# Expert weights in 13 pieces, block copies moved to VectorE, and new step orders in an eight-core gated delta rule and expert kernel

## The chip, the cores and the metric

The kernel runs on all 8 cores of one Trainium2 chip. Every core runs the same program on its own share of the data, and no core talks to another. The metric is the device time in microseconds (us) of the slowest core; lower is better. The median of 3 runs of the kernel before is 551.37 us (551.28 to 554.26).

## The reference

Input x has 4 sequences of 512 tokens with 256 features. It is normalised, goes through a gated delta rule attention with 16 heads of 128, and through a feed-forward part with 8 routed experts and a shared one; the two results are multiplied and added to x.

```python
def step(Sst, inp):                       # once per token, per head
    qt, kt, vt, gt, bt = inp
    Sst = Sst * jnp.exp(gt)[..., :, None]
    err = vt - jnp.einsum('bhk,bhkv->bhv', kt, Sst)
    Sst = Sst + bt[..., None, None] * kt[..., :, None] * err[..., None, :]
    ot = jnp.einsum('bhk,bhkv->bhv', qt, Sst)
    return (Sst, ot)
...
xn = _layernorm(x, axis=-1)
s = attn(xn)       # q,k,v projections, l2norm, causal 4-tap convolution, silu, delta rule, rms norm, gate, Wo
g = _silu(ffn(xn)) # top 2 of 8 experts (176 wide) and a shared expert (352 wide), silu(g)*u, down
x = x + s * g
```

All arrays are float32. The projection weights are Wq, Wk, Wv (256 x 2048), Wo (2048 x 256) and the expert weights gate, up (256 x 1760) and down (1760 x 256).

## The kernel before

**Tiling.** A core handles 512 tokens (4 tiles of 128) of one sequence and gives out the last 256. The recurrence is done in tiles of 128 tokens: for each tile the matrix of key products is built and a triangular system is inverted by doubling: levels 0 to 4 inside blocks of 32, level 5 (NEXT) joins pairs of blocks, level 6 (TOP) joins the two halves of 64. Per head the levels take three kinds of steps on TensorE. `pairs.l` forms the products of keys and queries (into pair_p; the operands are 128 rows by 32 or 64 columns), `x.l` multiplies by the inverse so far (into solve_p; 32x32, at the top 64x64), and `update.l` multiplies again. ScalarE copies results out (`keep.l`, `x.l`), VectorE applies decays (`decay_kb.l`, `decay_kq.l`), writes the update into T and transposes it (`flip.l`).

**The inverse's diagonal.** The blocks of 32 of the inverse (T) and of its transpose (U_blocks) must also stand on the diagonals of larger zeroed matrices, T_half (64x64) and U (128x128). Before, GpSimd writes T_half (step spread_t, line 461: two multiplications by a 0/1 mask of_block, over 64 partitions), SyncE copies the first two blocks of U by DMA (spread_u) and ScalarE the last two (spread_late, line 993).

**After the inverse** come, tile by tile, the err, state, rest and out steps (back_p and o_p), which carry the state. Beside all this stand the projections of later heads (q_proj L513, k_proj L538, v_proj L553, f_proj L531, gate_proj L568, each 128x128 with up to 512 columns), their norms (q_sum, k_sum) and convolutions (`conv` on VectorE, line 1129), the transposes turn_v and turn_kb (L562, L587), and a part of the expert work (the chunk steps, heads 16 to 18 of the count).

**The order.** Each engine has a table of step names (PE_ORDER, ACT_ORDER, DVE_ORDER, POOL_ORDER, SP_ORDER). `run` walks it once per slot; an entry `name.i@a` is done for head slot + a. So the tables set the order of the work on every engine by hand, and semaphores set the waits between engines. The slots start at -3; two of them (OPENING) come before the routing of the experts, the rest (HEADS) behind it. Steps of up to four heads are mixed in a slot. The step query_pairs (L577) is done once per head, and I use its starts to mark heads.

**Loads.** SyncE issues all transfers on one queue. In `load(n)`, once a slot, it sends the weights of head n (512 KB) and the beta rows (256 KB), and in the slots of n = 2, 3, 4 and 5 one whole expert array each: gate_w (1760 KB), up_w (1760 KB), down_w (1664 KB) and its last rows (96 KB). With n = 15 it sends Wo (2048 KB). Then come the copies for U and AqT. The last stage, `experts`, does the remaining chunks and the two output products for each half of the tokens (y).

Of the kernel before, what the change touches and what calls it, by code (L numbers as in the profile page):

```python
# [12 lines left out]
P = 128  # L13
# [26 lines left out]
TURNS_LEFT = 3  # L40
EARLY_CHUNKS = TURN * TURNS_LEFT
# [9 lines left out]
    query_pairs@1 q_proj@2 err.0@0 pairs.0@1 f_proj@2 pairs.1@1 state.0@0 k_proj.1@2 rest.1@0 x.1@1  # L51
    pairs.2@1 chunk_weight.0@1 err.1@0 q_sum@2 chunk_weight.1@1 update.1@1 state.1@0 chunk_weight.2@1
    pairs.3@1 x.2@1 rest.2@0 k_sum@2 chunk_gate.0@2 err.2@0 update.2@1 pairs.4@1 state.2@0 x.3@1 out.2@0
    rest.3@0 update.3@1 err.3@0 v_proj.0@2 chunk_up.0@2 x.4@1 out.3@0 pairs.5@1 v_proj.1@2 chunk_gate.1@2
    out_sum@0 update.4@1 chunk_gate.2@2 x.5@1 pairs.6@1 update.5@1 chunk_up.1@2 k_proj.0@3 turn_kb@1
    x.6@1 chunk_up.2@2 gate_proj@2 turn_v@2 update.6@1"""
ACT_ORDER = """
    query_top@0 keep_next@0 silu_k@1 spread_late@0 kb_tok@0 x.6@0 silu_q@1 silu_v@1 solved@0 ln_set@1
    err.0@0 chunk_silu@1 q_square@2 f_abs@2 keep.1@1 f_relu@2 f_exp@2 k_square@2 x.1@1 err.1@0 keep.2@1
    f_square@2 q_norm@2 keep.3@1 f_large@2 x.2@1 f_log@2 err.2@0 k_norm@2 keep.4@1 x.3@1 tap.0@2 err.3@0  # L60
    tap.1@2 decay@2 out_square@0 keep.5@1 query_next@1 x.4@1 tap.2@2 out_norm@0 x.5@1 silu_set@2
    keep_top@1"""
DVE_ORDER = """
    decay_kb.0@1 query_diag@1 start_early@1 start_late@1 keep_queries.0@1 u0@1 flip.0@1 decay_kb.1@1
    state.0@0 chunk_prod.1@1 decay_kq.1@1 keep_queries.1@1 rest.1@0 decay_kb.2@1 decay_kq.2@1
    chunk_prod.2@1 keep_queries.2@1 update.1@1 chunk_hidden.0@1 state.1@0 flip.1@1 decay_kb.3@1 q_norm@2
    rest.2@0 keep_queries.3@1 decay_kq.3@1 series@2 update.2@1 chunk_hidden.1@1 decay_kb.4@1 state.2@0
    flip.2@1 f_pick@2 rest.3@0 chunk_hidden.2@1 k_norm@2 keep_queries.4@1 update.3@1 conv.0.1@2
    decay_kq.4@1 conv.0.2@2 conv.1.1@2 flip.3@1 decay_kb.5@1 decay_kq.5@1 update.4@1 conv.1.2@2 flip.4@1
    conv.1.3@2 conv.2.1@2 decay_kb.6@1 conv.2.2@2 conv.0.3@2 conv.2.3@2 out_norm@0 gate@0 decay_kq.6@1  # L70
    chunk_prod.0@2"""
POOL_ORDER = """
    keys_beta@1 f_sum@2 spread_t@1 tree@2"""
# [20 lines left out]
def gated_delta_moe(nc, x, wh, head_params, wb, wfa, wga, a_log, rms_scale, wo,  # L94
# [3 lines left out]
    with top:  # L98
# [26 lines left out]
def attention(nc, sb, pb, sem, k, ctx, x, wh, head_params, wb, wfa, wga, a_log, rms_scale, wr_t, ident_d,  # L125
              masks_d, masks_u_d, beta_scratch, expert_weights):
# [13 lines left out]
    of_block = sb(ctx, "of_block", [P, 2])  # L140
# [92 lines left out]
    xnT_p = (proj0, proj1)  # L233
# [96 lines left out]
    with nc.Block() as block:  # L330
        @block.sync
        def _(sp):
# [28 lines left out]
            sp.dma_start(of_block[:, :], masks_d[:, NEXT, 0:2]).then_inc(s.consts_loaded, 16)  # L361
# [6 lines left out]
            for l in range(1, BLOCK_LEVELS):  # L368
# [1091 lines left out]
```

## Time and profile before

| | value |
|---|---|
| median of 3 runs | 551.37 us |
| profiled execution | 549.96 us, of which the slowest core's span is 548.0 us |
| spans of the 8 cores | 532.6 to 548.0 us |
| TensorE busy (matmul, weight load) | 473.4 us (86%), 326.4 us (60%) |
| VectorE, ScalarE, GpSimd busy | 347.4, 359.6, 104.2 us |
| DMA | 24.34 MB in 25146 packets |
| first and last start of query_pairs | 46.0 and 449.7 us |
| last stage (experts) | from 506.3 us |

The profile shows the slowest core, core 0. Its page lists the chain that ended last, which here covers only the last stage (TensorE lines 1341 and 1367 with 5% of the span), so the heads have to be read from the timeline of TensorE and from busy times by stretch. A matmul in float32 stands as two rows of the trace, each with its weight load (PEld). A matmul's duration includes the pipeline, so successive rows overlap, and the time that a block really takes is from its start to the next one's start. "issue" names idle time in which the engine waited for nothing that the profile shows. The granted clock of TensorE has two levels, 1.2 and 2.4 GHz; the profile gives its mean as a share of 2.4 GHz.

### The profile page before, as it was taken

How to read it: one execution, taken by the hardware profiler on the slowest of the kernel's cores; microseconds unless marked ns; L12 is line 12 of the kernel's file. 1: busy time of each engine (PE TensorE's matmuls, PEld its weight loads, DVE VectorE, ACT ScalarE, POOL GpSimd, SP SyncE). 2: the span in 40 equal slices, each digit the busy share in tenths (PEclk: the TensorE clock that was granted, in tenths of full speed). 3: DMA queues.
4: the chain of work that ended last, by engine and by line, in shares of the span. 5: the costliest groups of instructions: out<-in, count | busy, mean ns of one | idle time of the engine just before them, and what ended most of it. 6: DMA issues, size and time to landing. Idle time of an engine off the chain costs nothing. (4 is left out here: it accounts for less than half of the span.)

```text
span 548.0 us, 22877 instructions; the slowest of 8 cores (532.6 to 548.0 us)
## 1 busy us (share of the span) xinstructions
PE 473.4 (86%) x9388; PEld 326.4 (60%) x9388; DVE 347.4 (63%) x916; ACT 359.6 (66%) x868; POOL 104.2 (19%) x185
## 2 busy tenths in 40 slices
PE   3756786969999999899999999989979979898997
PEld 2323455646666666657665666657556757566786
DVE  2473564848785678668878888787857785224200
ACT  2636584857886688768879898888957891616100
POOL 1020030403040314030403133140304030000000
PEclk9965697979997799979999999999978996969899
DMA  5214144070202020102102020201240000000000
GB/s 115 77 43 98 58 59 139 13 179 8 69 11 59 5 63 11 57 7 63 51 19 65 4 65 7 63 8 62 77 145 6 4 9 4 9 1 1 24 10 11
DMA packets 25146, 24.34 MB, mean 44 GB/s; under 512 B 14931, under 2 KB 20403, under 8 KB 25043
## 3 DMA queue, kind: packets, MB, share of 16 engines
q1 hardware_dynamic: 25043, 22.87, 16.0%
q8 instruction: 76, 1.25, 0.9%
q14 instruction: 27, 0.22, 0.1%
HBM read 21.49 MB, written 0.29 MB: 40 GB/s over the span
## 5 line engine op out<-in xcount | busy, mean ns | idle before, releaser
L1198 DVE TENSOR_TENSOR KB<-KB,tree 128x256 f32<-128x256 f32 (+1 forms) x112 | 46.0, 411 | 58.1 <-PE pair_p L602 32.8
L434 POOL TENSOR_TENSOR f_fix<-f_series,f_pos 128x512 f32<-128x512 f32 x16 | 20.3, 1267 | 243.4 <-DVE f_series L1143 243.4
L1005 ACT ACTIVATE err<-back_p 128x128 f32<-128x128 f32 x64 | 17.7, 277 | 56.9 <-PE back_p L709 56.8
L1209 DVE TENSOR_TENSOR KQ<-KQ,tree 128x384 f32<-128x384 f32 x96 | 51.8, 540 | 0.1
L553 PE MATMUL fv_p<-xnT,weights 128*128 128x512 f32 x64 | 41.1, 732 | 1.4 <-DVE f_series L1143 1.4
L451 POOL TENSOR_TENSOR tree<-tree 128x384 f32<-128x384 f32 (+2 forms) x96 | 40.0, 417 | 7.9 <-ACT tree L892 1.6
L655 PEld LDWEIGHTS solve_p<-T,pairT 32*32 32x32 f32 x2048 | 24.8, 114 | 26.4 <-issue 21.9
L1226 DVE COPY_PREDICATED T<-masks_t,solve_p 128x64 f32<-128x64 uint32 x64 | 15.5, 243 | 37.2 <-PE solve_p L678 36.7
L602 PEld LDWEIGHTS pair_p<-KQ,KB 128*32 128x32 f32 x2048 | 24.7, 118 | 21.0 <-issue 17.9
L461 POOL TENSOR_SCALAR T_half<-T,of_block 64x128 f32<-64x128 f32 x32 | 18.8, 596 | 96.1 <-DVE T L1226 96.1
L602 PE MATMUL pair_p<-KQ,KB 128*32 128x16 f32 (+1 forms) x2048 | 32.6, 198 | 5.0 <-issue 4.3
L655 PE MATMUL solve_p<-T,pairT 32*32 32x16 f32 x2048 | 31.7, 186 | 5.8 <-issue 5.7
L538 PE MATMUL proj<-xnT,weights 128*128 128x512 f32 x64 | 35.9, 643 | 0.7 <-DVE acc_k L1129 0.7
L1129 DVE SCALAR_TENSOR_TENSOR acc_v<-fv_p,par,acc_v 128x511 f32<-128x511 f32 (+2 forms) x48 | 35.5, 740 | 0.3 <-ACT acc_v L848 0.2
L1129 DVE SCALAR_TENSOR_TENSOR acc_k<-proj,par,acc_k 128x511 f32<-128x511 f32 (+2 forms) x48 | 35.1, 731 | 0.2
L974 ACT ACTIVATE X<-solve_p 128x64 f32<-128x64 f32 (+1 forms) x96 | 24.6, 257 | 14.8 <-PE solve_p L655 11.1
L715 PE MATMUL back_p<-err,KB_tok 128*128 128x128 f32 x96 | 26.2, 359 | 0.7 <-ACT err L1005 0.7
L678 PEld LDWEIGHTS solve_p<-X,U_blocks 32*32 32x32 f32 x1536 | 18.3, 114 | 14.3 <-issue 10.9
L696 PE MATMUL back_p<-state,KQ 128*128 128x128 f32 x96 | 23.4, 330 | 3.3 <-DVE state L1255 2.2
L709 PEld LDWEIGHTS back_p<-rest,U 128*128 128x128 f32 x96 | 18.2, 218 | 12.4 <-DVE rest L1247 6.1
L709 PE MATMUL back_p<-rest,U 128*128 128x128 f32 x96 | 24.6, 342 | 0.5 <-DVE rest L1247 0.4
L678 PE MATMUL solve_p<-X,U_blocks 32*32 32x16 f32 x1536 | 23.5, 186 | 1.6 <-issue 1.1
(198 smaller groups left out, 1158.3 us busy)
## 6 DMA issues: line engine op xcount, KB each, us to landing
weights<-in_wh SPq DMA_DIRECT2D x16, 512.0 KB, 3.7
betaT<-beta_scratch SPq DMA_DIRECT2D x16, 256.0 KB, 4.0
wo_s<-in_wo SPq DMA_DIRECT2D x1, 2048.0 KB, 11.2
gate_w<-in_gate_t SPq DMA_DIRECT2D x1, 1760.0 KB, 12.7
up_w<-in_up_t SPq DMA_DIRECT2D x1, 1760.0 KB, 13.2
down_w<-in_down_t SPq DMA_DIRECT2D x1, 1664.0 KB, 13.9
AqT<-Aq_blocks SPq DMA_DIRECT2D x64, 8.0 KB, 1.8
V_tok<-in_x SPq DMA_DIRECT2D x1, 512.0 KB, 4.6
```

What stands on the lines that cost most here:

```text
L451: pool.tensor_tensor(decays(n, l + 1).unsqueeze(2), of[:, :, 0:1], of[:, :, 1:2], ALU.mult).then_inc(s.tree_step, 1)
L538: last = pe.matmul(proj1[:, :], weight(n, HK + i), xnT[:, i, :], start=(i == 0), stop=(i == HK - 1))
L553: last = pe.matmul(fv_p[:, :], weight(n, 2 * HK + i), xnT[:, i, :], start=(i == 0), stop=(i == HK - 1))
L602: last = pe.matmul(out.rearrange("p (c s l) -> p c s l", c=parts, l=1 << l), KB[:, tokens(j)][:, span(b)], right(here, l), start=True, sto ...
L655: last = pe.matmul(solve_p[span(b), j, 0:BLOCK // 2].rearrange("p (s l) -> p s l", l=1 << l), pairT[span(b), l % 2, j, :], left(T[span(b), ...
L678: last = pe.matmul(solve_p[span(b), j, BLOCK // 2:BLOCK], inverse[span(b), :], X[span(b), j, 0:BLOCK // 2], start=True, stop=True)
L709: pe.matmul(err_p, U[:, n % 2, j, :], rest[:, j % 2, :] if j else V_tok[:, n % 3, 0, :], start=True, stop=True).then_inc(s.err_filled, 1)
L715: pe.matmul(state_p, KB_tok[:, n % 2, j, :], err[:, j % 2, :], start=True, stop=True).then_inc(s.state_filled, 1)
L974: act.activation(dst, src, ACT.Copy).then_inc(s.x_kept, 1)
L1129: dve.scalar_tensor_tensor(out=acc, in0=src, scalar=param(n, tap), in1=acc, op0=ALU.mult, op1=ALU.add).then_inc(conv_step[z], 1)
L1198: dve.tensor_tensor(early, early, of[:, 0:last // (2 * L), 1:2].broadcast_to([P, last // (2 * L), L]), ALU.mult).then_inc(s.decay_step, 1)
L1209: dve.tensor_tensor(late, late, of[:, :, 0:1].broadcast_to([P, (KQT * P - first) // (2 * L), L]), ALU.mult).then_inc(s.decay_step, 1)
```

## The change

Five things are changed.

1. Expert weights: each of gate_w and up_w is loaded in four pieces of 440 KB, down_w in three of 512 KB, one of 128 and the last rows of 96 KB; 13 in all, one with each head from n = 2 to 14. Wo is loaded in four pieces of 512 KB, all in the slot of n = 15.
2. T_half is zeroed once, and its two diagonal blocks are then copied by VectorE (two copies of 32 partitions); GpSimd no longer does it, and of_block with its load goes. The last two blocks of U are copied by VectorE as well instead of by ScalarE.
3. The X copy of level 6 on ScalarE takes all 128 partitions instead of 64.
4. The transposed input of the opening goes to solve_p instead of proj0.
5. The tables of TensorE, ScalarE, VectorE and GpSimd are other ones. SyncE's is the same.

```diff
+EXPERT_LOADS = 4 * HK + -(-(FM - 1) // 4) + 1
+WO_LOADS = 4
...
 PE_ORDER = """
-    query_pairs@1 q_proj@2 err.0@0 pairs.0@1 f_proj@2 pairs.1@1 state.0@0 k_proj.1@2 rest.1@0 x.1@1
...
+    k_proj.0@2 k_proj.1@2 query_pairs@1 chunk_up.2@1 state.0@0 q_proj@2 pairs.0@1 rest.1@0 pairs.1@1
+    err.1@0 x.1@1 chunk_weight.0@1 pairs.2@1 update.1@1 q_sum@2 state.1@0 x.2@1 chunk_weight.1@1
...
 POOL_ORDER = """
-    keys_beta@1 f_sum@2 spread_t@1 tree@2"""
+    keys_beta@1 f_sum@2 tree@2"""
...
-            late_loads = [(k.gate_w[:, :, :], gate_t.rearrange("(k p) n -> p k n", p=P)),
...
+            half = FALL // 2
+            late_loads = [(k.gate_w[:, i, c:c + half], by_rows(gate_t)[:, i, c:c + half])
+                          for i in range(HK) for c in (0, half)]
...
-                if 2 <= n < 6:
+                if 2 <= n < 2 + EXPERT_LOADS:
                     sp.dma_start(*late_loads[n - 2]).then_inc(k.weights_loaded, 16)
-                elif n == H - 1:
-                    sp.dma_start(*late_loads[-1]).then_inc(k.wo_loaded, 16)
+                if n == H - 1:
+                    for h in range(0, H, H // WO_LOADS):
+                        sp.dma_start(k.wo_s[:, h:h + H // WO_LOADS, :], wo_by_head[:, h:h + H // WO_LOADS, :]
+                                     ).then_inc(k.wo_loaded, 16)
...
-                dst, src = ((X[LATE, :, :], solve_p[LATE, :, 64:128]) if l == TOP else
+                dst, src = ((X[:, :, :], solve_p[:, :, 64:128]) if l == TOP else
...
+            def spread_half(n):
+                dve.wait_ge(s.T_updated, UPDATES * (n + 1))
+                at_least(dve, s.solve_filled, x_at(n - 1, TOP) if n else 0)
+                if n == 0:
+                    dve.wait_ge(s.zeros_set, 6)
+                for b in range(BLOCKS // 2):
+                    last = dve.tensor_copy(T_half[span(b), :, span(b)], T[span(b), n % 2, :, :])
+                last.then_inc(s.T_spread, 1)
+
+            def spread_late(n):
+                dve.wait_ge(s.flipped, FLIPS * (n + 1))
+                at_least(dve, s.err_filled, NT * (n - 1))
...
+                for b in range(BLOCKS // 2, BLOCKS):
+                    last = dve.tensor_copy(U[span(b), n % 2, :, span(b)], U_blocks[span(b), n % 2, :, :])
+                last.then_inc(s.late_spread, 1)
```

What stands in the programs shows the moves. The names are destination <- sources. On TensorE, the last quarter of a head before, from update.4 (L678) on; L660 is x.5, L629 pairs.6, L538 k_proj.0, L587 turn_kb, L663 x.6, L688 update.6:

```order
L678 MATMUL solve_p<-X,U_blocks 32x16 x16
L660 MATMUL solve_p<-T,pairT_next 32x32 x8
L629 MATMUL pair_p<-KQ,KB 64x64 x2
...
L538 MATMUL proj<-xnT,weights 128x512
L587 MATMUL pair_p<-ident,KB 128x128 x3
L663 MATMUL solve_p<-T_half,pairT_top 64x64 x4
L568 MATMUL proj<-gaT,weights 128x256
L562 MATMUL ssq_p<-ident,acc_v 128x128 x4
L688 MATMUL solve_p<-U,X 64x64 x4
```

The same place now (the lines of these steps have the same numbers in both programs):

```order
L678 MATMUL solve_p<-X,U_blocks 32x16 x16
L729 MATMUL o_p<-KQ,state 128x128
L731 MATMUL o_p<-AqT,err 128x128
L660 MATMUL solve_p<-T,pairT_next 32x32 x8
...
L740 MATMUL o_p<-o_rs,ones 128x256
L568 MATMUL proj<-gaT,weights 128x256
L663 MATMUL solve_p<-T_half,pairT_top 64x64 x4
L562 MATMUL ssq_p<-ident,acc_v 128x128 x4
L587 MATMUL pair_p<-ident,KB 128x128 x3
L688 MATMUL solve_p<-U,X 64x64 x4
```

The out products of tile 2 now stand between update.4 and x.5, out_sum (L740) and gate_proj (L568) between pairs.6 and x.6, and both transpositions between x.6 and update.6.

On TensorE around the start of a head (L577 is query_pairs, L513 q_proj, L531 f_proj, L709 err, L715 state, L696 rest, L602 pairs.0 and pairs.1), before:

```order
L688 MATMUL solve_p<-U,X 64x64 x4
L577 MATMUL pair_p<-kq,KB 32x32 x8
L513 MATMUL proj<-xnT,weights 128x259 x2
L709 MATMUL back_p<-V_tok,U 128x128
L602 MATMUL pair_p<-kq,KB 32x16 x8
L602 MATMUL pair_p<-kq,KB 32x32 x8
L531 MATMUL fv_p<-faT,weights 128x512
```

And now:

```order
L688 MATMUL solve_p<-U,X 64x64 x4
L531 MATMUL fv_p<-faT,weights 128x512
L709 MATMUL back_p<-V_tok,U 128x128
L538 MATMUL proj<-xnT,weights 128x512 x2
L577 MATMUL pair_p<-kq,KB 32x32 x8
L715 MATMUL back_p<-err,KB_tok 128x128
L513 MATMUL proj<-xnT,weights 128x259 x2
L602 MATMUL pair_p<-kq,KB 32x16 x8
L602 MATMUL pair_p<-kq,KB 32x32 x8
L696 MATMUL back_p<-state,KQ 128x128
```

f_proj, err.0 and both steps of k_proj now stand ahead of query_pairs, state.0 behind it.

On SyncE's queue, the slot of n = 4 before:

```order
L340 DMA weights<-in_wh 128x1024
L345 DMA betaT<-beta_scratch 128x512
L387 DMA down_w<-in_down_t 128x13x256
L408 DMA U<-U_blocks 32x4x32 x2
L398 DMA AqT<-Aq_blocks 32x2x32 x4
```

And the same slot now (L395 is the load of a piece, L418 and L408 are the copies for U and AqT):

```order
L340 DMA weights<-in_wh 128x1024
L345 DMA betaT<-beta_scratch 128x512
L395 DMA gate_w<-in_gate_t 128x880
L418 DMA U<-U_blocks 32x4x32 x2
L408 DMA AqT<-Aq_blocks 32x2x32 x4
```

The piece stands where the whole array stood, and is a quarter of gate_w.

## Rows read from the trace of the kernel before

**Rows 1.** Busy time by stretch: us; busy time (instructions) by engine; PEclk, DMA share, GB/s.
```profile
271.99:394.10 122.11, 114.33 (x2851) 78.79 (x2850) 101.13 (x260) 104.62 (x261) 31.77 (x55) 1.00 0.13 39
...
46.00:138.96 92.96, 76.02 (x1677) 49.19 (x1677) 57.57 (x148) 60.42 (x147) 19.22 (x33) 0.84 0.35 82
138.96:271.99 133.03, 123.36 (x2848) 84.16 (x2846) 101.27 (x260) 104.82 (x261) 31.74 (x55) 0.92 0.14 36
394.10:425.20 31.10, 26.94 (x577) 18.63 (x580) 20.38 (x52) 21.06 (x53) 6.34 (x11) 0.84 0.30 96
```

**Rows 2.** Timeline of TensorE (start, us, what, idle before), and one stretch behind it.
```profile
81.64 0.36 PE L655 MATMUL solve_p<-T,pairT 32*32 32x16 f32 x21
85.41 0.30 PE L655 MATMUL solve_p<-T,pairT 32*32 32x16 f32 x11 [3.40 <-issue]
...
85.41:92.72 7.31, 6.56 (x150) 4.56 (x151) 3.96 (x12) 3.64 (x10) 0.00 (x0) 0.59 0.40 155
```

**Rows 3.** Queues (packets, MB, share): page; 69:83 us; 83:85 us. Then the page's issues.
```profile
q8 instruction: 76, 1.25, 0.9%
...
q1 hardware_dynamic: 897, 0.91, 46.1%
...
q8 instruction: 1, 0.02, 2.9%
...
weights<-in_wh SPq DMA_DIRECT2D x16, 512.0 KB, 3.7
betaT<-beta_scratch SPq DMA_DIRECT2D x16, 256.0 KB, 4.0
...
gate_w<-in_gate_t SPq DMA_DIRECT2D x1, 1760.0 KB, 12.7
```

**Rows 4.** Timeline of TensorE, last quarter of a clean head.
```profile
290.35 0.44 PE L660 MATMUL solve_p<-T,pairT_next 32*32 32x32 f32 x16 [0.45 <-DVE T L1226]
...
291.91 1.13 PE L538 MATMUL proj<-xnT,weights 128*128 128x512 f32 x2
293.10 0.52 PE L587 MATMUL pair_p<-ident,KB 128*128 128x128 f32 x3
293.95 0.65 PE L663 MATMUL solve_p<-T_half,pairT_top 64*64 64x64 f32 x8 [0.33 <-ACT U L984]
...
296.08 0.68 PE L688 MATMUL solve_p<-U,X 64*64 64x64 f32 x8 [0.41 <-ACT X L974]
```

**Rows 5.** Timeline of TensorE in the head after: one step before different neighbours.
```profile
300.11 0.49 PE L715 MATMUL back_p<-err,KB_tok 128*128 128x128 f32 x2
300.44 1.02 PE L538 MATMUL proj<-xnT,weights 128*128 128x512 f32 x2
301.30 0.38 PE L696 MATMUL back_p<-state,KQ 128*128 128x128 f32 x2
...
303.60 0.49 PE L715 MATMUL back_p<-err,KB_tok 128*128 128x128 f32 x2
304.02 0.46 PE L602 MATMUL pair_p<-KQ,KB 128*32 128x16 f32 x32
```

**Rows 6.** Timeline of VectorE at the start of the head that begins at 271.99.
```profile
272.39 0.43 DVE L1198 TENSOR_TENSOR KB<-KB,tree 128x256 f32<-128x256 f32 x1 [0.54 <-PE pair_p L577]
272.73 0.22 DVE L1173 TENSOR_TENSOR Aq_blocks<-pair_p,ident_block 128x64 f32<-128x64 f32 x1
272.87 0.55 DVE L1153 TENSOR_TENSOR KQ<-kq,tree 128x384 f32<-128x384 f32 x1
273.33 0.55 DVE L1164 TENSOR_TENSOR KQ<-kq,tree 128x384 f32<-128x384 f32 x1
...
275.95 0.29 DVE L1255 COPY state<-back_p 128x128 f32<-128x128 f32 x1
276.15 0.55 DVE L1209 TENSOR_TENSOR KQ<-KQ,tree 128x384 f32<-128x384 f32 x1
```

**Rows 7.** Groups of instructions by line: busy us, mean ns; idle before, releaser.
```profile
L461 POOL TENSOR_SCALAR T_half<-T,of_block 64x128 f32<-64x128 f32 x32 | 18.8, 596 | 96.1 <-DVE T L1226 96.1
```

More of the change, by code:

```diff
@@ L50 @@
 PE_ORDER = """
-    query_pairs@1 q_proj@2 err.0@0 pairs.0@1 f_proj@2 pairs.1@1 state.0@0 k_proj.1@2 rest.1@0 x.1@1
[L52 to L55, printed above, removed]
@@ L56 @@
-    x.6@1 chunk_up.2@2 gate_proj@2 turn_v@2 update.6@1"""
-ACT_ORDER = """
[L58 to L62, printed above, removed]
@@ new lines @@
+    err.1@0 x.1@1 chunk_weight.0@1 pairs.2@1 update.1@1 q_sum@2 state.1@0 x.2@1 chunk_weight.1@1
+    pairs.3@1 rest.2@0 update.2@1 k_sum@2 err.2@0 x.3@1 v_proj.0@2 pairs.4@1 update.3@1 chunk_weight.2@1
+    state.2@0 v_proj.1@2 chunk_gate.0@2 rest.3@0 x.4@1 pairs.5@1 err.3@0 update.4@1 out.2@0 x.5@1 out.3@0
+    update.5@1 pairs.6@1 chunk_up.0@2 out_sum@0 gate_proj@2 x.6@1 chunk_gate.1@2 turn_v@2 turn_kb@1
+    update.6@1 f_proj@3 chunk_gate.2@2 err.0@1 chunk_up.1@2"""
+ACT_ORDER = """
+    query_top@0 x.6@0 silu_set@1 solved@0 silu_k@1 kb_tok@0 err.0@0 silu_q@1 f_abs@2 silu_v@1 ln_set@1
+    f_exp@2 f_relu@2 keep.1@1 f_square@2 chunk_silu@1 q_square@2 x.1@1 f_large@2 keep.2@1 err.1@0 f_log@2
+    k_square@2 x.2@1 q_norm@2 keep.3@1 tap.0@2 x.3@1 err.2@0 k_norm@2 keep.4@1 decay@2 tap.2@2 x.4@1
+    keep.5@1 query_next@1 err.3@0 tap.1@2 x.5@1 out_square@0 keep_next@1 keep_top@1 out_norm@0"""
@@ L452, in decay_tree @@
                                        ALU.mult).then_inc(s.tree_step, 1)
-            def spread_half(n):
-                pool.wait_ge(s.T_updated, UPDATES * (n + 1))
-                at_least(pool, s.solve_filled, x_at(n - 1, TOP) if n else 0)
-                if n == 0:
-                    pool.wait_ge(s.par_ready, 3)
-                for b in range(BLOCKS // 2):
-                    last = pool.tensor_scalar(T_half[:, :, span(b)], T[EARLY, n % 2, :, :], of_block[EARLY, b:b + 1],
-                                              None, ALU.mult)
-                last.then_inc(s.T_spread, 1)
-            run(POOL_ORDER, (*OPENING, *HEADS), dict(f_sum=f_sum, keys_beta=keys_beta, tree=decay_tree, spread_t=spread_half))
+            run(POOL_ORDER, (*OPENING, *HEADS), dict(f_sum=f_sum, keys_beta=keys_beta, tree=decay_tree))
         @block.tensor
@@ L985, in keep_next @@
                 last.then_inc(s.next_kept, 1)
-            def spread_late(n):
-                act.wait_ge(s.flipped, FLIPS * (n + 1))
-                at_least(act, s.err_filled, NT * (n - 1))
-                if n == 0:
-                    act.wait_ge(s.zeros_set, 4)
-                for b in range(BLOCKS // 2, BLOCKS):
-                    last = act.activation(U[span(b), n % 2, :, span(b)], U_blocks[span(b), n % 2, :, :], ACT.Copy)
-                last.then_inc(s.late_spread, 1)
             def solved(n):
@@ L1038, in _ @@
                                 keep=keep_keys, kb_tok=kb_tok, query_next=query_next, keep_top=keep_top, query_top=query_top,
-                                x=copy_x, spread_late=spread_late, keep_next=keep_next, solved=solved, err=err_copy, out_square=out_square,
+                                x=copy_x, keep_next=keep_next, solved=solved, err=err_copy, out_square=out_square,
                                 out_norm=out_norm, chunk_silu=chunk_silu)
@@ L1291, in _ @@
                                 keep_queries=keep_queries, decay_kb=decay_kb, decay_kq=decay_kq,
-                                update=update, flip=flip, rest=rest_of, state=state_of, out_norm=out_norm, gate=gate,
+                                update=update, flip=flip, spread_t=spread_half, spread_late=spread_late, rest=rest_of, state=state_of, out_norm=out_norm, gate=gate,
                          chunk_prod=chunk_product, chunk_hidden=chunk_weighted)
```

50 lines of the change are left out of this document (28 added, 22 removed).

## Prediction

> **What bounds the kernel now.** I read the stretches first, then the order of work inside one head. Sixteen heads follow one another on every core; I count a head from one start of the masked query product (step query_pairs, line 577) to the next. Five heads in a row at full clock take 122.11 us, 24.4 us each, with TensorE busy for 114.3 us of it [rows 1]. VectorE is busy for 20.2 us a head and ScalarE for 20.9, so TensorE sets the pace and the others have about 3.5 us to spare. The first three heads take 92.96 us, or 31.0 each, at a mean clock of 0.84 [rows 1]. The excess over 3 x 24.4 is 19.7 us. These are the heads in which the three large expert loads run. The five heads behind them take 133.03 us (26.6 each) at 0.92 with no such load, and the head in which Wo is loaded takes 31.10 [rows 1].
>
> Why a load stops TensorE shows inside the second head. A block of 32 identical small matmuls breaks off after 21 and goes on 3.40 us later; the idle time is "issue", so no semaphore of the program is awaited [rows 2]. The queue rows tell what is: from 69 to 83 us only the data queue q1 moved anything; between 83 and 85 us one packet of the instruction queue q8 came, and 85.41 is where the matmuls resume [rows 2, 3]. So TensorE ran out of instructions while the weights, beta and up_w transfers (512, 256 and 1760 KB) filled the engines. Behind the stall the clock stands at 0.59 of full speed, a mixture of both levels, for 7.3 us [rows 2]. Stall and slow stretch together make the 6.6 us by which such a head is too long.
>
> Inside a clean head TensorE is held at four places, all in its last quarter [rows 4]: 0.45 us for VectorE's last 32-wide update before the pairs' next level, 0.33 for ScalarE's copies ahead of the top level, 0.41 for the X copy ahead of the last update, and one without an idle mark: k_proj.0 takes 1.19 us until the key transposes start (291.91 to 293.10), where the same step takes 0.86 between its own kind [rows 5] and 0.1 more when it follows another shape, so 0.23 is waiting for the last KB decay. Together 1.42 us a head.
>
> **Part 1, the expert weights.** The same bytes go in 13 pieces of 96 to 512 KB, one per head from the same place of SyncE's list (after beta), instead of four in four heads. The data queue then holds beta and a piece, 256 + 440 = 696 KB, where it held 256 + 1760. Every clean head before already had 512 + 256 = 768 KB together [rows 3] and lasted 24.4 us, so a burst of that size costs little. The weights go first and, as the last transposition of the inverse now comes earlier, so do the small copies in front of them, which draws the burst apart. Bounds for what the 13 pieces still cost: nothing, if a burst of 696 KB is as harmless as 768 KB; 19.7 us, if the cost goes by bytes (1.5 us a piece). I take 0.5 us a piece, 6.5 in all, since it is nearest to the clean heads. So -19.7 + 6.5 = -13.2 us. Wo is cut in four, but its four pieces are issued in one head behind each other, 2048 KB as before: its 6.7 us of excess stay.
>
> **Part 2, TensorE's order.** Work of a head is unchanged: only its place moves. Two prices count.
> Changes of shape: the product err x keys (L715, 128x128) lasts until the next start 0.33 us before another 128x128 and 0.42 before a 128x32 block [rows 5], so 0.09 us for leaving full width; entering I take at the same 0.09 to 0.10. The order of before has 13 full-width stretches a head, the new one 14 (rest.1, err.1, err.3 and v_proj.0 now stand alone, while f_proj, err.0 and both k_proj join). So +0.2 us.
> Waits: the x.5 wait goes, as out.2 (0.6 us) now stands between update.4 and x.5; the X copy of level 6 is hidden behind both transpositions (1.1 us) where it had gate_proj and one; keep_next and the KB decay are hidden behind out_sum and gate_proj. All four, 1.42 us, go. In their place come waits at the head's start, since both k_proj (0.86 each) moved ahead of query_pairs and VectorE's chain is now bare. By durations of [rows 6], from the start of query_pairs: VectorE begins at 0.40, diagonal 0.14, KB 0.34, two KQ 0.46 each, state 0.20: 2.0. TensorE stands at rest.1 at 1.99 and may go at 2.15. Masked copies and the first U end at 2.5, pairs.1 follows 2.57 to 2.96; then KB 0.34, masked copy 0.10, KQ 0.55 in full: 4.02. pairs.2 can start at 4.10, and TensorE, through err.1 and x.1, is there at 3.75. So 0.16 + 0.35 = 0.5 us new waiting. I carried the same working through the rest of the head and find TensorE never more than touching a wait: err.0, newly behind only f_proj, finds the solved copy ready although a table load of 1.28 us stands ahead of it on ScalarE.
> Sum a head: -1.42 + 0.2 + 0.5 = -0.7 us; fifteen intervals give -10.5. Bounds: 0, if latencies that I added up too tightly use it all, and -1.4 without the new waits, -21.
> The Trainium skill, page TensorEngine Tiling (Array Packing), section Key Properties, says that each change of tiling mode drains TensorE. By it all changes count, 34 a head against 32; at the 0.1 us of [rows 5] that is again 0.2 us, +3 in all, and speaks against the new order as much as my count does.
>
> **Part 3, the spreads.** GpSimd loses two operations of 596 ns a head [rows 7], TensorE's partner VectorE gains four small copies; nearest is its 128x128 copy of 0.29 us, 0.20 from start to start [rows 6], so +0.8 on VectorE: 20.2 + 0.8 = 21.0 us in a head of 23.7. ScalarE loses the two late copies. The tree of decays on GpSimd stood behind the T_half operations, which waited for VectorE; it now starts when its input is there. None of the three engines is on the path that sets the end: cost 0. If VectorE's cover went, the four copies would add at most 0.8 x 15 = 12 us.
>
> **Part 4, start and end.** f_proj of the second head moves ahead of the routing logits (+1 us), both k_proj and it fill the hole before the first query_pairs (-2 us). Net -1, bounds -3 and +2.
>
> **Sum.** The profiled execution spans 548.0 us: 548.0 - 13.2 - 10.5 - 1.0 = 523.3. The median of the runs is 551.4, 3.4 above that span, so 526.7, told as 527.
>
> **Rivals.**
> A, likeliest: as above, 515 to 538. Chance 0.57.
> B, the order gives nothing: the waits of the last quarter come back at the start of the head behind VectorE, which has four more copies. For it: the bare chain above is worked out to 0.1 us at each step. Against: a span of TensorE's own work of about 23 us is fixed. 527 + 10.5 = 537. Chance 0.14.
> C, stalls are shared out, not removed: the cost goes by bytes. For it: q8 brings 76 packets in the span [rows 3], one in 7 us, so more bursts meet more of them. Against: 768 KB in every clean head. 527 + 13.2 = 540. Chance 0.12. The Trainium skill, DMA: Bandwidth & Descriptors, section Queues, rings and completion order, says that each DMA engine takes its queues in turn, packet by packet. By that rule a packet of instructions waits for about one packet of data whatever the length of the transfer, so cutting a transfer would leave the cost per byte, which is C's result; the trace bears it out poorly, since no q8 packet came in 14 us [rows 3].
> D, more than that: no piece costs anything (-6.5), and the clock stays up in the heads that had no load (133.03 - 122.11 = 10.9). 527 - 17 = 510. Chance 0.09.
> E, slower: each piece makes a stall as a whole load did. 13 x 6.6 = 86, less 19.7, 10.5 and 1: 551 + 55 = 606. It decides from 31.2 / 13 = 2.4 us a piece. For it: a stall also costs clock, and 3.4 us of it were enough. Against: as for C. Chance 0.08, with some of it near 551.
>
> **How the numbers follow.** This kernel's measurement can tell about 1%, 5.5 us. Faster by over 1% (under 545.9): A, B, D and nearly all of C, 0.91. Within 1%: 0.04 (the mild end of E and a bad C); slower: 0.05, the rest of E. The range leaves out half of D, a little of C and E: 511 to 544.
>
> **What would show it.** Right: the first three heads last about 24 us at a clock near 1, with no "issue" gap over 1 us in a block of equal matmuls; the later clean heads last 23.5 to 24; the marks of [rows 4] are gone and about 0.5 us of waiting for VectorE stands at pairs.1 and pairs.2; the Wo head still takes about 30. Wrong: "issue" gaps in the heads with pieces, gaps ahead of x levels in mid-head, VectorE busy over 22 us a head, or a later first query_pairs than 46 us.

## The result, and the profile after

The changed kernel takes 559.63 us (median of 4 runs, 558.12 to 560.71) where the kernel before took 551.41 beside it (551.28 to 554.26): ratio 1.016, interval 1.0131 to 1.019. It is slower by 1.6%; 527 us was predicted. Medians are of all runs; ratios leave out executions in which the cores of one die show a lower clock than the others and take longer.

The page of the changed kernel (busy us, share, instructions; then slices, queues, issues):

```profile
span 557.8 us, 22885 instructions; the slowest of 8 cores (537.9 to 557.8 us)
PE 485.4 (87%) x9388; PEld 337.3 (60%) x9388; DVE 366.8 (66%) x979; ACT 342.4 (61%) x834; POOL 93.1 (17%) x154
...
PEclk9887698979988879977998797999968995988699
...
q8 instruction: 76, 1.25, 0.9%
...
gate_w<-in_gate_t SPq DMA_DIRECT2D x4, 440.0 KB, 5.8
```

TensorE has the same 9388 matmul rows, and 12 us more of busy time. The clock is now down all along the span. Stretches of the changed kernel, slowest core: the first three heads, the twelve behind them, then a good head, the head behind it and the head of Wo (columns as in [rows 1]):

```profile
43.41:132.09 88.68, 76.32 (x1679) 50.26 (x1679) 61.33 (x160) 58.00 (x144) 16.59 (x27) 0.82 0.17 47
...
132.09:459.49 327.40, 295.62 (x6823) 204.82 (x6822) 257.90 (x673) 240.61 (x601) 68.72 (x108) 0.90 0.19 49
...
271.02:295.27 24.25, 23.04 (x570) 15.99 (x569) 21.69 (x57) 19.90 (x51) 5.55 (x9) 1.00 0.21 62
295.27:326.83 31.56, 26.80 (x570) 18.36 (x569) 21.61 (x57) 20.21 (x51) 5.80 (x9) 0.84 0.19 46
402.41:434.95 32.54, 26.54 (x571) 18.08 (x570) 21.89 (x57) 20.17 (x51) 5.71 (x9) 0.79 0.28 78
```

The first three heads barely moved: 88.68 us for the 92.96 of [rows 1]. The 4 us gained there are lost several times over behind them: the twelve heads there take 327.40 us, where the slowest core took 310.7 before (138.96 to 449.7). Two neighbouring heads with the same instructions differ by 7.3 us. The timeline of TensorE, in the longer of the two:

```profile
298.83 0.37 PE L655 MATMUL solve_p<-T,pairT 32*32 32x16 f32 x26
299.45 0.38 PE L602 MATMUL pair_p<-KQ,KB 128*32 128x16 f32 x18 [0.25 <-DVE KQ L1199]
304.19 0.43 PE L602 MATMUL pair_p<-KQ,KB 128*32 128x32 f32 x14 [4.36 <-issue]
304.55 0.62 PE L678 MATMUL solve_p<-X,U 32*32 32x16 f32 x32
305.11 1.23 PE L523 MATMUL ssq_p<-rnorm_q,ones 128*128 128x259 f32 x2
```

A block of like matmuls breaks off and goes on 4.36 us later, as in [rows 2]; behind it the clock is at the lower level (the block of L678 takes 0.62 where it takes 0.44 in the good head). SyncE's timeline around the start of that head (295.27), and the queues in two stretches, 296.5 to 301.9 and 301.9 to 304.2:

```profile
292.03 0.44 SPq L340 DMA_DIRECT2D weights<-in_wh  x1
295.25 0.33 SPq L345 DMA_DIRECT2D betaT<-beta_scratch  x1
295.62 0.44 SPq L395 DMA_DIRECT2D down_w<-in_down_t  x1
...
q1 hardware_dynamic: 614, 0.74, 64.0%
...
q1 hardware_dynamic: 58, 0.05, 8.0%
q8 instruction: 1, 0.02, 2.5%
```

For 5.4 us only the data queue brought anything. Then one instruction packet came, and TensorE resumed. In the median over cores and heads, weights go out 3.7 us ahead of query_pairs, beta 0.1 us ahead and the piece 0.3 us behind it. Before, weights and beta went out 1.3 and 0.6 us ahead. The good head had its transfers too (DMA share 0.21 for 0.19); e11 below bears on why the one stops and the other does not.

The four waits of [rows 4] are gone as forecast. The same steps in the good head (x.5, x.6, update.6) and, from its start, the only mark in place of the forecast 0.16 and 0.35:

```profile
275.18 0.46 PE L602 MATMUL pair_p<-KQ,KB 128*32 128x16 f32 x32 [0.23 <-DVE KQ L1199]
...
286.61 0.44 PE L660 MATMUL solve_p<-T,pairT_next 32*32 32x32 f32 x16
...
289.87 0.68 PE L663 MATMUL solve_p<-T_half,pairT_top 64*64 64x64 f32 x8
...
291.39 0.68 PE L688 MATMUL solve_p<-U,X 64*64 64x64 f32 x8
```

### The profile page after: what moved, and what is told of

The parts are those of the page before. It is cut to its first block and busy times, and to the rows that moved or that the text cites. A ratio compares the mean times of both kernels' runs of the same rounds, so it can differ in the third digit from the quotient of the medians.

```text
span 557.8 us, 22885 instructions; the slowest of 8 cores (537.9 to 557.8 us)
## 1 busy us (share of the span) xinstructions
PE 485.4 (87%) x9388; PEld 337.3 (60%) x9388; DVE 366.8 (66%) x979; ACT 342.4 (61%) x834; POOL 93.1 (17%) x154
## 3 DMA queue, kind: packets, MB, share of 16 engines
q1 hardware_dynamic: 25603, 22.87, 15.7%
## 5 line engine op out<-in xcount | busy, mean ns | idle before, releaser
L1188 DVE TENSOR_TENSOR KB<-KB,tree 128x256 f32<-128x256 f32 (+1 forms) x112 | 47.9, 428 | 53.2 <-PE pair_p L602 48.4
L974 ACT ACTIVATE X<-solve_p 128x64 f32<-128x64 f32 (+1 forms) x96 | 24.7, 257 | 61.9 <-PE solve_p L655 54.8
L462 POOL TENSOR_TENSOR tree<-tree 128x384 f32<-128x384 f32 (+2 forms) x96 | 44.7, 465 | 106.9 <-ACT tree L892 100.6
L602 PEld LDWEIGHTS pair_p<-KQ,KB 128*32 128x32 f32 x2048 | 26.3, 122 | 36.7 <-issue 28.7
L602 PE MATMUL pair_p<-KQ,KB 128*32 128x16 f32 (+1 forms) x2048 | 34.1, 202 | 15.0 <-issue 10.8
L553 PE MATMUL fv_p<-xnT,weights 128*128 128x512 f32 x64 | 43.6, 772 | 0.0
L655 PEld LDWEIGHTS solve_p<-T,pairT 32*32 32x32 f32 x2048 | 26.0, 119 | 21.5 <-issue 15.7
L452 POOL TENSOR_TENSOR KB<-kq,betaT 128x512 f32<-128x512 f32 x16 | 20.3, 1268 | 106.6 <-ACT kq L915 106.6
L538 PE MATMUL proj<-xnT,weights 128*128 128x512 f32 x64 | 32.0, 624 | 0.0
L546 PE MATMUL ssq_p<-rnorm_k,ones 128*128 128x512 f32 x32 | 28.2, 978 | 2.5 <-ACT rnorm_q L824 1.5
L709 PEld LDWEIGHTS back_p<-rest,U 128*128 128x128 f32 x96 | 18.5, 221 | 16.8 <-issue 10.8
L696 PE MATMUL back_p<-state,KQ 128*128 128x128 f32 x96 | 25.6, 355 | 3.2 <-DVE state L1263 1.3
L696 PEld LDWEIGHTS back_p<-state,KQ 128*128 128x128 f32 x96 | 18.4, 222 | 13.3 <-DVE state L1267 6.0
L678 PE MATMUL solve_p<-X,U_blocks 32*32 32x16 f32 x1536 | 24.8, 191 | 1.6 <-issue 1.6
L715 PE MATMUL back_p<-err,KB_tok 128*128 128x128 f32 x96 | 24.8, 345 | 1.5 <-issue 1.5
L944 ACT ACTIVATE pairT<-pair_p 128x64 f32<-128x64 f32 x64 | 14.1, 220 | 19.6 <-PE pair_p L602 19.4
```

What stands on the lines that cost most here:

```text
L462: pool.tensor_tensor(decays(n, l + 1).unsqueeze(2), of[:, :, 0:1], of[:, :, 1:2], ALU.mult).then_inc(s.tree_step, 1)
L538: last = pe.matmul(proj1[:, :], weight(n, HK + i), xnT[:, i, :], start=(i == 0), stop=(i == HK - 1))
L546: pe.matmul(ssq_p[:, :], ones[:, :], rnorm_k[:, :], start=True, stop=True).then_inc(s.k_summed, 1)
L553: last = pe.matmul(fv_p[:, :], weight(n, 2 * HK + i), xnT[:, i, :], start=(i == 0), stop=(i == HK - 1))
L602: last = pe.matmul(out.rearrange("p (c s l) -> p c s l", c=parts, l=1 << l), KB[:, tokens(j)][:, span(b)], right(here, l), start=True, sto ...
L655: last = pe.matmul(solve_p[span(b), j, 0:BLOCK // 2].rearrange("p (s l) -> p s l", l=1 << l), pairT[span(b), l % 2, j, :], left(T[span(b), ...
```

## The experiments

**How the runs are told.** Behind each measured median stands the ratio to the kernel before on the same chip, with its interval. The profiled execution of each run was also read for all 8 cores, from the starts of query_pairs and the ends of TensorE's matmul rows. Means over the cores: "heads" is the sum of the 15 intervals from head to head, "low" the time in them at the lower granted clock, "stops" the idle times of TensorE over 0.7 us that end inside them (number, sum; the one that ends at the last query_pairs, 1.7 us in the new order, is not counted), "end" what follows the last start of query_pairs. Each row of these comes from one execution, and the executions of one kernel differ by 2 to 22 us, so a difference of a few us between two rows is a hint and no more. "New order" stands for changes 2 to 5 together; the orders were not tried without the copies moved to VectorE.

| run | median us | ratio | heads | low | stops | end |
|---|---|---|---|---|---|---|
| before | 551.4 | 1 | 395.4 | 46 | 8.0, 16.3 | 100.9 |
| after | 559.6 | 1.016 | 406.4 | 83 | 13.6, 25.3 | 97.2 |
| e1 new order, whole loads | 549.6 | 0.996 | 401.9 | 72 | 11.5, 24.5 | 96.0 |
| e2 old order, pieces | 556.2 | 1.010 | 397.9 | 41 | 11.6, 16.5 | 99.4 |
| e3 new order, loads in the opening | 538.3 | 0.975 | 385.3 | 46 | 11.4, 16.3 | 96.1 |
| e4 old order, loads in the opening | 536.3 | 0.976 | 381.1 | 24 | 7.0, 9.8 | 99.6 |
| e9 e3 with k_proj.1 moved in | 529.7 | 0.956 | 380.5 | 35 | 15.9, 15.7 | 95.6 |
| e10 e4 with k_proj.1 moved out | 549.7 | 0.988 | 392.2 | 26 | 6.4, 8.7 | 103.1 |
| e13 after, later issue | 531.8 | 0.966 | 380.1 | 30 | 10.3, 14.8 | 95.1 |
| e14 e13 with k_proj.1 moved in | 528.0 | 0.958 | 378.1 | 31 | 10.6, 12.8 | 96.6 |
| e16 before, later issue | 579.7 | 1.054 | 412.0 | 80 | 19.5, 29.8 | 99.4 |
| e17 e13 with Wo behind the last copies | 529.7 | 0.957 | 374.5 | 24 | 10.4, 11.8 | 99.2 |
| e18 e14 with Wo behind the last copies | 523.3 | 0.948 | 371.6 | 23 | 9.4, 8.4 | 98.3 |

**The change taken apart: e1 and e2.** e1 is the changed kernel with the loads of before; e2 is the kernel before with the 13 pieces and Wo in four.

```diff
-                if 2 <= n < 2 + EXPERT_LOADS:
+                if 2 <= n < 6:
                     sp.dma_start(*late_loads[n - 2]).then_inc(k.weights_loaded, 16)
```

> The changed kernel with its new orders and VectorE copies, but the expert weights loaded as before, in four transfers in the slots of n = 2 to 5, and Wo in one. Theory P (the 13 pieces starve TensorE of instructions in nearly every head and pull its clock down, the order by itself is as worked out): heads 3 to 11 fall back to 23.5 to 24.5 us each where the changed kernel has 23.5 to 31.6, the first three keep about 31, and the time is 535 to 545 us, faster than before by 1 to 3%. Theory O (the new order itself brings the stalls, because its instructions are denser or its slack is gone, and the pieces are innocent): heads 3 to 11 stay at 26 to 28 us and the time is 555 us or more.

> The kernel before with its orders and copies, but the expert weights in 13 pieces, one per head, and Wo in four. Theory P: issue gaps of 1 to 3 us appear in most heads, heads last 26 to 30 us, and the time is 560 to 575 us, slower than before by 2 to 4%. Theory O: the heads stay at 24 to 25 us, the first three fall from 31 to about 24.5, and the time is 530 to 538 us.

Measured: 0.9961 (0.9925 to 0.9997) and 1.0095 (1.0051 to 1.0138). The new order with whole loads gains 2 us and not 10.5, the pieces alone cost 5 us and do not gain 13. Together they cost 8.8, more than the sum of 3: in the new order, pieces for whole loads are 10.9 us dearer, in the old one 5.2. Neither run falls into the range of either theory: both causes are there, each smaller than its theory had it.

**Without any load among the heads: e3 and e4.** The four expert arrays go whole, right behind the second beta in the opening, in either order; Wo stays in its head.

```diff
+            for pair in late_loads:
+                sp.dma_start(*pair).then_inc(k.weights_loaded, 16)
             def load(n):
...
-                if 2 <= n < 6:
-                    sp.dma_start(*late_loads[n - 2]).then_inc(k.weights_loaded, 16)
```

> The changed kernel, but the four whole expert transfers are issued in the opening, right behind the two first beta rows, so that no head has any piece; Wo stays one transfer in the slot of n = 15. Theory P: no head before the one with Wo has a gap over 1 us, all last 23.5 to 24.5 us, the time is 515 to 530 us. Theory O: heads 3 to 11 stay at 26 to 28 us and the time is 545 us or more. If the opening takes the stall over, the first start of the masked query product comes later than 46 us, by up to 10 us.

> The kernel before with the four whole expert transfers in the opening and nothing else changed. Theory P: the first three heads fall from 31 to 24.5 us each and nothing else moves, so 528 to 538 us; the distance to the changed kernel with the same early loads is then what the order gives, 8 to 13 us. Theory O: 528 to 538 us as well, and faster than the changed kernel with the same early loads.

Measured: 538.3 us (0.9752, 0.9686 to 0.9818) and 536.3 (0.9759, 0.9693 to 0.9825). e4 is where it was expected; e3 lies between its two theories, and the 8 to 13 us that the order was to be ahead by are missing. So the loads among the heads cost in heads 395.4 - 381.1 = 14.3 us whole in the old order, 401.9 - 385.3 = 16.6 whole in the new, 397.9 - 381.1 = 16.8 in pieces in the old, and 406.4 - 385.3 = 21.1 in pieces in the new: 1.3 and 1.6 us a piece, as estimates from one execution each.

With no piece at all the new order is still not ahead. Its good heads are shorter (the shortest of the cores' heads 23.2 to 23.8 us, before 23.9) and its end is 3.5 us shorter, but its heads sum to 4.2 us more: TensorE is at the lower clock for 46 us and not 24. Two thirds of its stops stand 4.5 to 8.5 us behind query_pairs, and nearly all end 2.2 to 3.0 us (median 2.5) behind the start of a q8 packet. A short one in the run e3:

```profile
206.58 0.32 PE L591 MATMUL pair_p<-KQ,KB 128*32 128x16 f32 x16
207.47 0.33 PE L591 MATMUL pair_p<-KQ,KB 128*32 128x32 f32 x16 [0.58 <-issue]
```

Wo in the opening too (e5 and e6: 0.9694 and 0.9701) brought little more, with intervals that overlap those of e3 and e4: its head fell from 30.3 to 24.4 us and from 31.8 to 25.1, but the first head, now behind 2 MB more in the queue, rose from 27.9 to 33.1 and from 24.4 to 27.8.

**Without the other transfers: e7 and e8.** e3 and e4 with only 64 of 1024 weight columns and 32 of 512 betas loaded from the third head on.

```diff
-                sp.dma_start(weights[:, n % 2, :], wh[n]).then_inc(weights_loaded[n % 2], 16)
+                width = WCOLS if n < 2 else 64
+                sp.dma_start(weights[:, n % 2, 0:width], wh[n][:, 0:width]).then_inc(weights_loaded[n % 2], 16)
```

> The new order with the expert arrays in the opening; from the third head on the per-head transfers bring only 64 of 1024 weight columns and 32 of 512 betas (48 KB for 768 KB), so these heads compute with the weights of the first two: that part of the computation is left out. All instructions and waits stay. Wo stays in its late head as a control. Theory S (what the new order loses in its heads is late instructions while 768 KB are on their way): heads 0 to 12 fall from 25.7 us in the mean to 23.5 to 23.7 with no issue gap over 0.7 us, the clock stays near 1: 538.3 - 26 = about 512 us. Theory I (the gaps belong to the new order itself, as by its changes of shape or its waits): no change, 535 to 539. A third, T (half of each): around 525.

> The order of before with the expert arrays in the opening, and the same cut of the per-head transfers to 48 KB (the same part of the computation left out). Its heads lasted 24.7 us in the mean without pieces, 23.9 at the least. Theory S: 24.0 us a head, 536.3 - 11 = 525 us, so that the new order would now be about 12 us ahead of the old (0.5 us a head by its shorter clean head, and 4.5 at the end). Theory I: 533 to 536, and the old order stays level with the new.

Measured: 534.2 (0.9676) and 529.4 (0.9605). The theory that the bursts alone starve TensorE fell: the medians are 4 and 7 us lower and not 26 and 11, and for e7 the intervals overlap (0.9602 to 0.9751, e3 0.9686 to 0.9818). With next to nothing on the data queue such a stop is still there, and the head around it lasts 29.89 us (second row: clock 0.77, DMA share 0.04):

```profile
154.42 0.35 PE L593 MATMUL pair_p<-KQ,KB 128*32 128x16 f32 x18 [0.88 <-issue]
...
149.06:178.95 29.89, 28.62 (x570) 19.34 (x570) 22.04 (x57) 20.22 (x51) 5.50 (x9) 0.77 0.04 7
```

**The rate at which instructions are used: e9 and e10.** Every run has 76 q8 packets of 16 KB, and TensorE has 18,776 rows (matmuls and weight loads): 247 a packet, if q8 brings TensorE's instructions, which e11 below bears out. In 100 packets one or two come less than 3.4 us behind the last. From heads at full clock and without a stop I read how long TensorE's densest 384 rows take, one and a half packets: at the least 4.4 us in the old order, 3.7 in the new. They begin 6.6 us behind query_pairs in the old order, and 1.6 to 3.5 us behind it in the new. So e9 moves k_proj.1 (0.86 us, two matmuls) into that stretch, and e10 does the mirror image in e4.

```diff
-    k_proj.0@2 k_proj.1@2 query_pairs@1 chunk_up.2@1 state.0@0 q_proj@2 pairs.0@1 rest.1@0 pairs.1@1
-    err.1@0 x.1@1 chunk_weight.0@1 pairs.2@1 update.1@1 q_sum@2 state.1@0 x.2@1 chunk_weight.1@1
+    k_proj.0@2 query_pairs@1 chunk_up.2@1 state.0@0 q_proj@2 pairs.0@1 rest.1@0 pairs.1@1
+    err.1@0 x.1@1 k_proj.1@2 chunk_weight.0@1 pairs.2@1 update.1@1 q_sum@2 state.1@0 x.2@1 chunk_weight.1@1
```

> The new order with the expert arrays in the opening (538.3 us), and one full-width step moved back into the first third: k_proj.1 (0.86 us of two or so instructions) goes from ahead of query_pairs to behind x.1. What the cut of the per-head bursts left standing are gaps 4.5 to 8.5 us behind query_pairs that begin some 2.5 us after the start of a 16 KB instruction packet. Theory R (rate): one packet carries 256 of TensorE's instructions, packets come no closer than 3.5 us, so 73 instructions a us are supplied; the narrow blocks (64 instructions in 0.37 us) between 1.5 and 8.2 us need 77 a us in the new order and 70 in the old. With 0.86 us of wide work among them 512 instructions take 7.5 us, 68 a us: gaps over 0.7 us fall from 11 a core to about 5 (as in the old order), clock-low time from 54 us to about 25, heads from 25.7 to about 24.3 in the mean: 538 - 15 = about 523, and with the run-to-run scatter 520 to 530. Theory W (the place of a wide step does not matter, gaps go by something else, as shape changes): 536 to 541.

> The mirror image: the old order with the expert arrays in the opening (536.3 us), and k_proj.1 moved from the first third (at 3.8 us, behind state.0) to ahead of query_pairs, as the new order has it. Theory R (rate of instruction supply): the narrow blocks close up to over 73 instructions a us; gaps over 0.7 us rise from 7 a core to 10 or more, clock-low time in the heads from 24 us to 50 or more, total 545 to 552. Theory W (place does not matter): 534 to 540.

e9 gave 529.7 (0.9562, 0.9373 to 0.9751), 8.6 us under e3. It ran on another chip than e3, and the two intervals overlap; the same step gave 3.8 and 6.4 us in e14 and e18 below, always in the same direction, and each time with overlapping intervals. The densest 384 rows take at the least 4.4 us again. Behind the first head the time at the lower clock fell from 36 to 10 us. The first head went the other way: it is at the lower clock for 24 us in place of 10, and lasts 31.2 us in place of 27.9 (in e14 and e18 it is at the lower clock for 21 and 20 us; why is open). (Three quarters of its 15.9 stops, and 6.6 a core in e14 and e18, are not of this kind: TensorE is now at query_pairs too early and waits 0.74 us for GpSimd.)

```profile
248.77 0.33 PE L566 MATMUL pair_p<-kq,KB 128*32 128x32 f32 x16 [0.74 <-POOL KB L441]
```

One number of that expectation did not hold: over 6.7 us from 1.5 behind query_pairs TensorE uses 534 rows in e3 and 536 in e9, as many (478 in the old order); the difference lies in the shorter stretch.

e10 gave 549.7, as expected, but for another reason. It has no more stops than e4 (6.4, 8.7 us), and its densest 384 rows take 4.4 us at the least, as in e4: in the old order k_proj.1 did not stand in the densest stretch. What it did there was to cover VectorE's state, for which rest.1 now waits: from L715's start to L696's 0.87 us where it is 0.33 without waiting, 0.54 more. With 0.2 for its own new place every clean head became 0.8 longer (24.7 for 23.9), 12 us in 15.

```profile
236.43 0.49 PE L715 MATMUL back_p<-err,KB_tok 128*128 128x128 f32 x2
237.30 0.49 PE L696 MATMUL back_p<-state,KQ 128*128 128x128 f32 x2 [0.38 <-DVE state L1255]
```

**Are packets cut by the count of instructions? e11 and e12.** e3 and e4 with 128 satisfied waits on TensorE before the first head.

```diff
+            for _ in range(128):
+                pe.wait_ge(s.consts_set, 1)
```

> The new order with the expert arrays in the opening, and 128 satisfied waits (half a packet of instructions) put into TensorE's program before the first head. Theory R: packets are cut by the count of instructions, so the places of the instruction packets in every head move by about half their distance (2 us of the 4), and the gaps leave heads 0, 2, 5 and 7 for others; total within 1% of 538. Theory W (gaps belong to the step at which they stand): they stay where they are, at 4.6, 6.2 and 7.5 us of the same heads. If the added waits do not reach the program as instructions, nothing moves by either.

The packets moved: in the head with index 1 (the first is 0) they started 0.6, 4.8, 8.7 and 12.8 us behind query_pairs (median core) and now 4.0, 7.6, 11.2 and 14.9. Heads with index 3, 5, 8 and 10 are now the long ones (29.0, 27.6, 28.0, 28.5 us in the mean of the cores, 24.5, 26.2, 23.7, 25.5 in e3), and index 2 fell from 27.6 to 23.8. The other long heads of e3, index 0 and 7, stayed as they were (27.7 and 27.0 us). The head with index 8 on the slowest core, good in e3 (first row), stopped in e11 (the others):

```profile
248.87:272.91 24.04, 23.23 (x571) 15.93 (x570) 22.10 (x57) 19.79 (x51) 5.55 (x9) 1.00 0.14 39
```

```profile
255.99 0.43 PE L670 MATMUL solve_p<-X,U 32*32 32x16 f32 x30
258.07 0.24 PE L670 MATMUL solve_p<-X,U 32*32 32x16 f32 x2 [1.65 <-issue]
...
251.44:280.47 29.03, 26.96 (x570) 18.17 (x569) 21.53 (x57) 19.98 (x51) 5.80 (x9) 0.82 0.13 32
```

That the packets moved with waits put on TensorE alone shows that q8 brings its instructions, cut by count; and which heads are long depends in good part on where the cuts fall, and not on the step alone. The total was 546.9 (two runs, 0.9859 with 0.9665 to 1.0053), above the expected 1%; the mirror e12 gave 545.3 (0.9831), its long head moving from index 1 (28.3 us) to index 4 (28.4). The number and sum of stops in e11 are those of e3 (10.2 and 15.6 us a core for 11.4 and 16.3), yet its heads sum to 9.8 us more and it is at the lower clock for 70 us in place of 46. So a stop has no fixed price in clock, and why both totals rose is open.

**The same bytes at another place: e13, e14, e16.** One wait is changed: SyncE issues weights, beta and piece of a head when v_proj of the head in work is done.

```diff
-                at_least(sp, s.v_proj, n - 1)
+                at_least(sp, s.v_proj, n)
```

> The changed kernel with its 13 pieces and Wo in four, all as it is but for one wait: SyncE issues weights, beta and piece of a head only when v_proj of the head in work is done, some 12 us behind query_pairs in place of 0 to 4. The bytes a head are the same (1208 KB) and arrive by some 19 us, ahead of the small copies at 20.5. Theory R (what counts is how many instructions TensorE uses up while a packet of instructions is late; the rows of the sparse half use 17 to 55 a us, those of the first third 70 to 77): most of the pieces' 21 us go, 559.6 - 18 = about 541, range 535 to 546; low clock in the heads falls from 90 us to about 55. Theory B (a cost by bytes wherever they run): 556 to 562.

> The same with k_proj.1 moved behind x.1 as well. Theory R: both causes add up, the run before less the 8.6 us that this step brought with early loads: about 532, range 524 to 538. Theory B: about 550.

> The kernel before, with its four whole arrays in four heads and its own order, and the same later issue: when v_proj of the head in work is done, here 15 us behind query_pairs. Theory R: 1760 KB behind 768 take some 11 us and so reach 2 us into the next dense stretch, in place of all of it: the first three heads fall from 29 to 31 us (mean over the cores) to about 26, total 551.4 - 10 = about 541, range 536 to 547. Theory B: 549 to 554.

e13 gave 531.8, ratio 0.9655 (0.9549 to 0.976): 28 us under the changed kernel by one wait, with every byte and every piece the same, and 18 were expected. SyncE's issues there (the head starts at 223.18):

```profile
235.78 0.33 SPq L340 DMA_DIRECT2D weights<-in_wh  x1
236.16 0.68 SPq L345 DMA_DIRECT2D betaT<-beta_scratch  x1
236.88 0.43 SPq L395 DMA_DIRECT2D up_w<-in_up_t  x1
```

The heads fell by 26.3 us, which is more than the pieces' 21.1; stops went from 25.3 to 14.8 us and low clock from 83 to 30. With k_proj.1 moved in (e14) it is 528.0, by 3.8 less, and not by 8.6. That fits a dense stretch that costs less where no transfer meets it, but the intervals (0.9549 to 0.976, and 0.9482 to 0.9676) are too wide to show it. The same with the expert arrays in the opening (e15) gave 526.6 (0.9604).

e16 went the other way, 579.7 for the expected 541. In the old order v_proj is done later and k_proj.0 of the next head stands in the same head, about 20 us behind query_pairs: weights issued 17.7 us behind it (median) come too late. On the slowest core TensorE stands 26.8 us in all ahead of k_proj for them. And the product behind the inverse stands up to 6.2 us (marked "issue", too), while SyncE's small copies for U are issued behind 1760 KB: on the slowest core, in the window from 68 us on, they landed 11.5 us after their issue, against a median of 1.9 in the kernel before.

```profile
101.47 0.34 SPq L340 DMA_DIRECT2D weights<-in_wh  x1
...
107.11 2.08 PE L538 MATMUL proj<-xnT,weights 128*128 128x512 f32 x2 [2.91 <-DMA weights<-in_wh]
```

```profile
67.15 1.29 SPq L387 DMA_DIRECT2D gate_w<-in_gate_t  x1
68.53 2.31 SPq L408 DMA_DIRECT2D U<-U_blocks  x2
...
U<-U_blocks SPq DMA_DIRECT2D x2, 16.0 KB, 11.5
...
81.66 0.76 PE L709 MATMUL back_p<-V_tok,U 128*128 128x128 f32 x2 [6.25 <-issue]
```

**Wo: e17 and e18.** In e13 Wo's head still took 32.0 us, now by a stop of 4 to 5 us ahead of the first product that reads U. e17 and e18 issue its four pieces behind the last head's small copies.

> The changed kernel with the later issue (531.8 us) and Wo's four pieces issued behind the last head's small copies in place of two heads before. Theory P (the cost is the place: Wo stands ahead of the small copies of a head, or in its dense stretch): head 13 falls from 32.0 to about 24.3, nothing waits for Wo at the end, since some 75 us of the end part follow: 531.8 - 7.5 = about 524, range 519 to 528. Theory B (2048 KB cost 6 to 7 us wherever they run, now at the end): 530 to 534.

> The same with k_proj.1 behind x.1. With Wo two heads earlier this order took 528.0, with head 13 at 29.7 us. Theory P: 528 - 5.5 = about 522, range 518 to 526, the fastest of all. Theory B: 527 to 530.

Head 13 fell from 32.0 to 25.3 us in e17, while the end grew from 95.1 to 99.2, so that 2 us of the 7 were left over in the time (529.7, 0.9489 to 0.9653), between the ranges of the two theories. e18 gave 523.3, ratio 0.9483 (0.9421 to 0.9546), the fastest of all: 28 us under the kernel before. On its slowest core the twelve heads behind the third stay at full clock, 24.4 us each and 292.88 in all, where the changed kernel takes 327.40:

```profile
131.26:424.14 292.88, 275.05 (x6825) 190.30 (x6825) 258.25 (x673) 240.47 (x601) 68.01 (x108) 1.00 0.18 50
```

## Why the prediction was wrong

**Part 1, "0.5 us a piece", is the step that failed most.** The pieces cost 1.6 us each in the new order and 1.3 in the old one, the whole loads together 14 to 17 (19.7 in the forecast). Rival C had that price, 1.5 us a piece, its upper bound. The argument against it, 768 KB in every clean head, was read wrong in two ways. The 768 KB were not free (e8 gained 7 us without them, e7 4, which its interval leaves open). And they were harmless by their place: in the kernel before, beta has landed 3.6 us behind query_pairs in the median, while the densest 384 rows begin at 6.6. In the changed kernel these begin at about 2 us, beta lands at 4.0 and the piece at 5.4, inside them. I saw that the burst would be "drawn apart" and took it for a help; beta waits for the keys and drew the piece with it into the first 6 us of the head, where the new order uses up instructions fastest.

C's mechanism did not hold either: e13 moves the same bytes and wins 28 us, so a byte has a price by its place. The Trainium skill, DMA: Bandwidth & Descriptors, section Queues, rings and completion order, has each DMA engine take its queues in turn, packet by packet. No run here shows that: in the changed kernel 5.4 us passed with the data queue at 64% and no q8 packet, but the trace does not tell when the packet was asked for. What e13 rules out is the step from the rule to a cost per byte, which the forecast made in rival C.

**Part 2, "-10.5", has its waits right and its sum wrong.** The four waits are gone, the new ones are 0.23 us and not 0.5, the good heads last 23.4 to 24.3 (forecast 23.5 to 24). Rival B spoke of waits coming back behind VectorE; they did not. The gain was given back by something no part priced: the new order packs narrow blocks in a row (384 rows in 3.7 us for 4.4), and more packets come late. In e3 against e4 that is 22 us more at the lower clock and 6.5 us more of stops, against a gain that I sized at 10. e9 points to it for one step: with 0.86 us of wide work moved in, the median is 8.6 us lower (3.8 and 6.4 in the other two pairs). That the density of the rows is the cause is thus argued from four orders, and shown by none alone, as the old and the new order differ in much else. That moving an order can lose by the rate of instructions was among no rival.

**Part 3** held: GpSimd fell from 104.2 to 93.1 us busy, VectorE rose by 19 us (12 were forecast) to 366.8, and no new wait for either beyond the 0.23 stands in the good heads. The costs of the spreads were not tried alone. **Part 4**: over the cores the first query_pairs came 1.3 us earlier in the mean (42.9 to 45.5 us for 44.6 to 46.0), near the -1 of the forecast; the end is 3.7 us shorter, which no part had in it.

**Wo**: "its 6.7 us stay" was right for this change (29.9 us in the mean of the cores, before 30.7). The range's end at 544 left out what happened. Rival E, slower, had the sign and not the mechanism: a piece was nowhere near 6.6 us, and the result was reached without its 2.4 us a piece, since the order's gain was missing too.

Left open: how far ahead TensorE's instructions are asked for, why the first head of e5 and e6 grows when Wo is in the opening, why it is at the lower clock for so long in e9, e14 and e18, and why e11 and e12 are slower as a whole.

## What to carry to other kernels

Idle TensorE time marked "issue" in the middle of like matmuls was late instructions in this kernel. Look for the instruction packet that ends it, count how many instructions TensorE uses around it, and see which transfer is under way. It may pay to keep wide work between narrow blocks (three pairs of runs point that way, none beyond its noise). Issue bulk transfers where TensorE's instructions are few, but ahead of their own deadline and behind small copies that someone waits for. Cutting the transfers gained nothing here while the pieces ran at the same place of the loop: it cost 5.2 us in the old order and 10.9 in the new.

## What was not expected of the hardware

- One 16 KB packet of the instruction queue holds about 250 of TensorE's rows (18,776 rows, 76 packets); packets came no closer than 3.2 us, and TensorE resumed 2.2 to 3.0 us behind a packet's start. 128 waits ahead of everything moved the later packets (by 2.1 to 3.4 us in the head with index 1), and with them some of the long heads.
- A stop of 1 to 2 us can cost several: in e11 the head with a 1.65 us stop was 5.0 us longer than the same head in e3 (29.03 for 24.04), its clock at 0.82.
- One changed wait on SyncE's queue was worth 28 us in the new order with pieces, and cost 28 us in the old order with whole arrays.
